# The channel product moved behind N13, the bias as a rank-1 term in a full 128-row operand

## The chip, the cores and the metric

The kernel runs on one core of one Trainium2 chip. The metric is device time in microseconds (us) of the kernel's execution, the median of several runs. A launch moves 16.8 MB of input `x` in, 16.8 MB of output out, and in between computes four stacked linear layers for 128 batches.

## The reference, cut to what matters

`x` is 128 batches of 64 channels by 512 time steps. Each layer adds its output to its input:

```python
x = x + L0(x)   # per batch b: out[d,t] = sum_c x[c,t] * w0[subject[b]][c,d] + bias[subject[b]][d]
x = x + L1(x)   # along t: x @ W_base^T + LoRA(Wt, A[e], B_w[e], Wp) * scaling[e],  e = adapter 1 of b (4 of them)
x = x + L2(x)   # per batch: out[d,t] = sum_c x[c,t] * w2[condition[b]][c,d]
x = x + L3(x)   # along t: x @ W^T + (x @ A[a]^T) @ Bm[a]^T * s[a],  a = adapter 2 of b (8 of them)
```

L0 and L2 act on the 64 channels of a batch, L1 and L3 on its 512 time steps. So for a batch the result is `L^T (x N)` plus a bias term: `L = (I + w0)(I + w2)` is a 64x64 matrix on the channels, and `N = (I + W_base^T)(I + W3^T)` plus terms of rank 16 from the adapters is a matrix on time. The channel side and the time side can be applied in either order. The bias, added after L0, becomes beta = bias (I + w2), one number per channel, times the column sums of the batch's N, one number per time step: a product of rank 1.

## The kernel before, in words

Two batches make a pair of 128 rows; there are 64 pairs (`t`), in 16 groups (`h`) of GP = 4 (`j`). All products are in f32 or in fp32r; for fp32r a value is split in a high part (a cast, `..._hi`, on ScalarE, ACT) and a low part (value minus high, `minus_hi`, line 559, on VectorE, DVE), and a product is three matmuls: high by high, high by low, low by high.

**Setup** (about the first 56 us). Weights are loaded on SP's queue, the small inputs on ACT's. TensorE (PE) builds the low-rank factors, the product N13 of the two 512x512 matrices (line 330, kept in `n13` as high and low), and the tables: `u_table` (the left low-rank factors, split, for 32 combinations of adapters) in SBUF and `r_table` (the right ones) in DRAM. The 128 matrices `w2` are gathered, get an identity added and go back to DRAM (`w2_batch`).

**One pair in the loop**, in PE's order (lines 392 to 428): `z` (four matmuls of 256 columns, line 402, of the split y with the pair's `u_sb`); twelve matmuls of 512 columns of y with N13 (line 413); in pairs 0 and 1 of a group the channel products for the next group (line 342) and in pair 0 its bias product (line 351); the channel product of the pair after next, `y = x^T L`, in f32 with four matmuls of 128 columns (line 361, `y_product`), which also puts time on the partitions; and two matmuls with the gathered low-rank rows `r_sb`, with the high and the low part of z (lines 426, 427). The last of them ends the pair's result in `out_ps`.

**Round that, per pair.** ACT: swaps the halves of z (`zx`, lines 531 and 532), copies the result of the pair before out (line 516), casts y to its high part (line 511), casts z (line 544), reads the subject of two batches from SBUF into registers (line 448, `value_load`) and copies their w0 matrices (line 454). DVE: reads the combination of two batches into registers (line 711), adds z and zx to `zw` (line 758), adds beta to y (`y_plus_beta`, line 701), gathers the pair's u matrices (line 717), makes the low part of z and of y (line 559). GpSimd (POOL): adds and masks z (`zs`, `zm`, lines 842, 844), gathers the pair's rows of `r_table` by an indirect DMA (line 815), and once a group multiplies bias and w2 (`bw_f`, line 805). Per group: low parts of w2 and bw, two evacuations of the channel products (line 689), one of beta (line 695). SP: stores every pair's output (line 254), loads x by the group of four pairs and w2 by the group.

**Order.** It is written out by hand: every engine runs its own list in order, and waits for semaphores (`need`, `wait_ge`). Two groups at each end are unrolled; six rounds of a loop hold the rest.

Of the kernel before, what the change touches and what calls it, by code (L numbers as in the profile page):

```python
# [48 lines left out]

def group_use(h, parity):

    return (h + 2 - parity) // 2


def build(nc, x, subjects, conditions, adapters, bias, w0t, w2, wbase, w3t, wt, wpt, a1t, bwt, a3t, bmt,
          scale1, scale3, out):
    r_table = nc.dram_tensor("r_table", [2 * (R1_ROWS + Q3_ROWS), T], f32).ap()
    w2_batch = nc.dram_tensor("w2_batch", [B, C * C], f32).ap()

    ctx = ExitStack()
    with ctx:
# [3 lines left out]
        def sem(name):  # L81
# [3 lines left out]
        yt_ps, z_ps, out_ps, l_ps, beta_ps = bank[0:2], bank[2:4], bank[4:6], bank[6], bank[7]  # L85
# [4 lines left out]
        wt_sb = sb("wt_sb", [128, KT, T])  # L90
        wpt_sb = sb("wpt_sb", [128, KT, T])
        a1t_sb = sb("a1t_sb", [128, KT, E1 * RK])
        bwt_sb = sb("bwt_sb", [128, KT, E1 * RK])
        a3t_sb = sb("a3t_sb", [128, KT, E3 * RK])
        q3_sb = sb("q3_sb", [128, T])
        scale1_sb = sb("scale1_sb", [128, E1])
        scale3_sb = sb("scale3_sb", [128, 1])
        bias_sb = sb("bias_sb", [NS, 2, C])
        subj_i = sb("subj_i", [NS, B], i32)
        subj_f = sb("subj_f", [NS, B])  # L100
        cond_sb = sb("cond_sb", [B, 1], i32)
        row_i = sb("row_i", [128, 1], i32)
        row_f = sb("row_f", [128, 1])
        second = sb("second", [128, 1])
        r_row = sb("r_row", [128, 3])
        r_of_a = sb("r_of_a", [128, PAIRS])
        onehot = sb("onehot", [NS, B])
        adapters_sb = sb("adapters_sb", [128, 2, B], i32)
        combo_sb = sb("combo_sb", [128, B], i32)
        r_rows = sb("r_rows", [128, PAIRS], i32)  # L110
        w0_table = sb("w0_table", [128, NS, C], f32r)

# [6 lines left out]
        q_sb = sb("q_sb", [128, KT, 2, E1 * RK])  # L119
        qn_sb = sb("qn_sb", [128, T])  # L120
        qa_sb = sb("qa_sb", [128, E3, E1 * RK])
        q3_hi = sb("q3_hi", [128, T], f32r)
        q3_lo = sb("q3_lo", [128, T], f32r)
        n13 = sb("n13", [128, KT, 2, T], f32r)
        pg_f = sb("pg_f", [128, KT, (E1 + E3) * RK])
        pg = sb("pg", [128, 2, KT, (E1 + E3) * RK], f32r)
        u_table = sb("u_table", [128, COMBOS, KT, 2, RB], f32r)


        r_f = wpt_sb[:, :, :]  # L130
        r_hi = u_table[:, 0:8, :, :, :].rearrange("p m k h r -> p (m k h r)").rearrange("p (a n) -> p a n", n=T)
        r_lo = u_table[:, 8:16, :, :, :].rearrange("p m k h r -> p (m k h r)").rearrange("p (a n) -> p a n", n=T)
        bias_cols = sb("bias_cols", [128, B])

        late = sb("late", [128, 2, GP, T])
        w2_rows = late[:, :, :, :].rearrange("p i j t -> p (i j t)")
        x_sb = [sb("x_sb0", [128, GP, T])[:, :, :], late[:, 0, :, :]]
        w0_b = [sb(f"w0_b{i}", [128, GP, 128], f32r) for i in range(2)]
        w2_f = [sb(f"w2_f{i}", [128, GP, 128]) for i in range(2)]
        w2_b = sb("w2_b", [128, GP, 2, 2, C], f32r)  # L140
        bw_f = sb("bw_f", [128, GP, 128])
        w0_f = bw_f[:, :, :].rearrange("p j n -> p (j n)").rearrange("p (s c) -> p s c", s=NS)
        bw_b = sb("bw_b", [128, GP, 128], f32r)
        l_sb = [sb(f"l_sb{i}", [128, GP, 128]) for i in range(2)]
        beta_sb = [sb(f"beta_sb{i}", [128, GP, 128]) for i in range(2)]

        r_at = [sb(f"r_at{i}", [128, 1], i32) for i in range(GP)]
        r_sb = [sb(f"r_sb{i}", [128, T], f32r) for i in range(2 * GP)]
        y_f = [sb(f"y_f{i}", [128, KT, 128]) for i in range(2)]
        y_sb = [sb(f"y_sb{i}", [128, KT, 2, 128], f32r) for i in range(2)]  # L150
# [6 lines left out]
        z_lo = [sb(f"z_lo{i}", [128, 128], f32r) for i in range(2)]  # L157
        out_sb = [late[:, 1, i, :] for i in range(GP)]


        loaded = {n: sem("loaded_" + n) for n in
                  ("bwt", "w3t", "a3t", "bmt", "wbase", "wt", "a1t", "scales", "bias", "subjects", "adapters", "cond", "w0")}
        wpt_loaded = [sem(f"wpt_loaded{i}") for i in range(2)]
        x_loaded = [sem(f"x_loaded{i}") for i in range(2)]
        w2_loaded = [sem(f"w2_loaded{i}") for i in range(2)]
        w2_first_stored = sem("w2_first_stored")
        w2_gathered, w2_plus_i, w2_stored = sem("w2_gathered"), sem("w2_plus_i"), sem("w2_stored")
# [3 lines left out]
        own_half_ready = sem("own_half_ready")  # L171
        const_ready, zeroed = sem("const_ready"), sem("zeroed")
# [3 lines left out]
        combo_ready, onehot_ready, bias_cols_ready = sem("combo_ready"), sem("onehot_ready"), sem("bias_cols_ready")  # L176
        n3_ready, q3_ready, n1_ready = sem("n3_ready"), sem("q3_ready"), sem("n1_ready")
        q_done, q_ready = sem("q_done"), sem("q_ready")
        qa_done, qa_ready = sem("qa_done"), sem("qa_ready")
# [16 lines left out]
        out_done, out_copied = sem("out_done"), sem("out_copied")

        chunks = "(k p) n -> p k n"
        x_rows = x.rearrange("b c t -> (b c) t").rearrange("(g j p) t -> g p j t", j=GP, p=128)
        out_rows = out.rearrange("b c t -> (b c) t").rearrange("(q p) t -> q p t", p=128)  # L200

        block = ctx.enter_context(nc.Block())


        @block.sync
        def _(sp):
            sp.dma_start(bwt_sb[:], bwt.rearrange(chunks, p=128)).then_inc(loaded["bwt"], 16)
            for i in range(2):
                chunk = slice(KT // 2 * i, KT // 2 * (i + 1))
                sp.dma_start(wpt_sb[:, chunk, :], wpt.rearrange(chunks, p=128)[:, chunk, :]).then_inc(wpt_loaded[i], 16)  # L210
            sp.dma_start(a3t_sb[:], a3t.rearrange(chunks, p=128)).then_inc(loaded["a3t"], 16)
            sp.dma_start(n3_sb[:], w3t.rearrange(chunks, p=128)).then_inc(loaded["w3t"], 16)
            sp.dma_start(q3_sb[:], bmt).then_inc(loaded["bmt"], 16)
            sp.dma_start(wbase_sb[:], wbase.rearrange(chunks, p=128)).then_inc(loaded["wbase"], 16)
            sp.wait_ge(loaded["wbase"], 16)
            sp.dma_start(wt_sb[:], wt.rearrange(chunks, p=128)).then_inc(loaded["wt"], 16)
            sp.dma_start(a1t_sb[:], a1t.rearrange(chunks, p=128)).then_inc(loaded["a1t"], 16)

            def fetch_w2(h, parity):

# [5 lines left out]
            def fetch_x(h, parity):  # L226
                sp.dma_start(x_sb[parity], x_rows[bass.ds(h, 1)].rearrange("o p j t -> (o p) j t")
                             ).then_inc(x_loaded[parity], 16)

# [4 lines left out]
            def store_r_table(hl, ready, r_part, q3_part):  # L234
                sp.wait_ge(ready, 5)
                sp.dma_start(r_part1[hl].rearrange("c p n -> p c n"), r_part.bitcast(f32)).then_inc(table_stored, 16)
                sp.dma_start(q3_part2[hl], q3_part[:].bitcast(f32)).then_inc(table_stored, 16)

            w2_groups = w2_batch.rearrange("(g q) (d c) -> g q d c", q=2 * GP, c=C)
# [7 lines left out]
            fetch_x(0, 0)  # L247
# [9 lines left out]
            def group(h, parity):  # L257

                for j in range(GP):
                    if j == 0 and before_end(h, 1):  # L260
                        need(sp, yt_done, GP * h)
                        fetch_x(h + 1, 1 - parity)
                    if j == 0 and before_end(h, 2):
                        need(sp, bw_f_ready, h + 1)
                        need(sp, w2_b_ready, h + 1)
                        fetch_w2(h + 2, parity)
                    if j or not isinstance(h, int) or h > 0:
                        store(GP * h + j - 1, (j - 1) % GP)

            every_group(nc, EN.SP, group)  # L270
            store(PAIRS - 1, GP - 1)
            for slot in range(GP):
                sp.wait_ge(out_stored[slot], 16 * GROUPS)

# [10 lines left out]


# [16 lines left out]

# [581 lines left out]
```

## Time and profile before

| | |
|---|---|
| median of 3 runs | 383.39 us (383.2 to 383.55) |
| span of the profiled execution | 383.3 us |
| PE busy | 353.8 us, 92% |
| PE weight loads busy | 292.3 us, 76% |
| DVE busy | 270.9 us, 71% |
| ACT busy | 184.8 us, 48% |
| POOL busy | 163.6 us, 43% |
| DMA | 66.94 MB, mean 175 GB/s |

The span is the time from the first to the last instruction of the execution that the hardware profiler recorded. The profile has no separate figure for the time of that execution; its span is 0.1 us under the median. The share of an engine says how long it was busy, not that it was what everything waited for; the chain of waits says that. Time in an answer of the trace is counted from the start of the span.

### The profile page before, as it was taken

The numbers are of one execution on the slowest core, as the hardware profiler recorded it, in microseconds if no ns is written. First come the engines' busy times: TensorE is split into PE (matmuls) and PEld (weight loads), VectorE is DVE, ScalarE is ACT, GpSimd is POOL, SyncE is SP. The second block draws the span as 40 slices with busy tenths as digits, with TensorE's granted clock in tenths as the row PEclk, the third lists the DMA queues.
The fourth block names the chain that finished last, engine by engine and source line by source line (L and its number), as shares of the span: only waits on it lengthen the run. The fifth ranks groups of instructions, "written<-read, shape, count | busy, mean of one in ns | idle before, by whom it ended". The sixth has DMA issues, their size and how long they took to land.

```text
span 383.3 us, 7678 instructions
## 1 busy us (share of the span) xinstructions
PE 353.8 (92%) x1918; PEld 292.3 (76%) x1918; DVE 270.9 (71%) x571; ACT 184.8 (48%) x502; POOL 163.6 (43%) x284
## 2 busy tenths in 40 slices
PE   7699399899999999999999999999999999999995
PEld 6466257787878787878787887878787878788883
DVE  2583578777777878777777777777778787777541
ACT  1032734655545455545363656554454555454442
POOL 1110604445454645444546454454546454444410
PEclk9899799999999999999999999999999999999999
DMA  5998981382838373645547373727372746364311
GB/s 168 312 326 278 331 273 56 114 245 83 248 110 229 106 217 135 202 126 187 168 135 221 96 236 108 244 82 246 109 246 86 213 139 211 117 198 132 118 69 62
DMA packets 46881, 66.94 MB, mean 175 GB/s; under 512 B 22024, under 2 KB 22672, under 8 KB 46608
## 3 DMA queue, kind: packets, MB, share of 16 engines
q1 hardware_dynamic: 39920, 47.46, 39.7%
q0 software_dynamic: 5264, 18.88, 15.2%
q10 hardware_dynamic: 1680, 0.40, 0.5%
q8 instruction: 7, 0.11, 0.1%
q14 instruction: 10, 0.08, 0.1%
HBM read 45.23 MB, written 21.50 MB: 174 GB/s over the span
## 4 chain that ended last, share of the span: by engine, by line
PE 66%; DVE 14%; ACT 6%; issue 5%; DMA 3%; ACTq 3%; DVEq 1%; SPq 0%; POOLq 0%; POOL 0%
PE bank L413 34%; PE bank L361 11%; PE bank L402 9%; DVE y_sb L559 8%; PE bank L426 3%; DMA n_sb<-w3t 3%; PE bank L427 3%; DVE y_f L701 3%; ACTq L448 3%; ACT y_sb L511 2%; ACT zx L532 2%; PE bank L330 1%; PE bank L310 1%; PE bank L342 1%; ACT z_hi L544 1%
## 5 line engine op out<-in xcount | busy, mean ns | idle before, releaser
L413 PE MATMUL bank<-n,y_sb 128*128 128x512 f32 x768 | 188.9, 395 | 0.0
L413 PEld LDWEIGHTS bank<-n,y_sb 128*128 128x128 f32 x768 | 140.3, 188 | 28.1
L842 POOL TENSOR_TENSOR zs<-zw 128x128 f32<-128x128 f32 x64 | 29.5, 460 | 159.1 <-DVE zw L758 159.1
L531 ACT COPY zx<-bank 64x256 f32<-64x256 f32 x64 | 23.7, 370 | 132.8 <-PE bank L402 132.8
L758 DVE TENSOR_TENSOR zw<-bank,zx 128x256 f32<-128x256 f32 x64 | 27.2, 425 | 64.7 <-ACT zx L532 64.4
L815 POOL DMA_INDIRECT r_sb<-r_table,r_at x64 | 65.0, 1016 | 11.4 <-issue 2.8
L559 DVE TENSOR_TENSOR y_sb<-y_f,y_sb 128x512 fp32r<-128x512 f32 x64 | 65.3, 1021 | 0.0
L402 PEld LDWEIGHTS bank<-y_sb,u_sb 128*128 128x128 f32 x256 | 37.8, 188 | 24.0 <-issue 16.3
L402 PE MATMUL bank<-y_sb,u_sb 128*128 128x256 f32 x256 | 42.4, 287 | 13.2 <-DVE y_sb L559 13.1
L511 ACT CAST y_sb<-y_f 128x512 fp32r<-128x512 f32 x64 | 39.8, 621 | 20.7 <-DVE y_f L701 20.7
L717 DVE CAST u_sb<-u_table 128x256 fp32r x128 | 48.3, 420 | 0.0
L701 DVE TENSOR_TENSOR y_f<-bank,beta_sb 128x512 f32<-128x512 f32 x64 | 43.5, 680 | 1.5 <-PE bank L361 1.5
L516 ACT COPY late<-bank 128x512 f32<-128x512 f32 x64 | 37.5, 586 | 2.7 <-PE bank L427 1.1
L361 PEld LDWEIGHTS bank<-l_sb,x_sb 128*128 128x128 f32 x256 | 33.0, 191 | 2.5 <-issue 1.0
L361 PEld LDWEIGHTS bank<-l_sb,late 128*128 128x128 f32 x256 | 33.0, 191 | 1.9
L361 PE MATMUL bank<-l_sb,late 128*128 128x128 f32 x256 | 33.7, 275 | 0.0
L361 PE MATMUL bank<-l_sb,x_sb 128*128 128x128 f32 x256 | 33.7, 275 | 0.0
L844 POOL TENSOR_TENSOR zm<-zs,own_half 128x128 f32<-128x128 f32 x64 | 30.8, 482 | 5.0
L454 ACT CAST w_b<-w_table 128x64 fp32r x128 | 24.7, 240 | 13.3 <-issue 13.3
L426 PE MATMUL bank<-r_sb,z_hi 128*128 128x512 f32 x64 | 30.6, 477 | 0.5 <-DVE z_lo L559 0.5
L559 DVE TENSOR_TENSOR z_lo<-zm,z_hi 128x128 fp32r<-128x128 f32 x64 | 18.7, 293 | 15.7 <-ACT z_hi L544 15.7
L689 DVE TENSOR_REDUCE l_sb<-bank 64x128 f32<-64x256 f32 x64 | 26.7, 417 | 1.4 <-PE bank L342 1.0
(88 smaller groups left out, 330.2 us busy)
## 6 DMA issues: line engine op xcount, KB each, us to landing
out<-late SPq DMA_DIRECT2D x64, 256.0 KB, 2.0
x_sb<-x SPq DMA_DIRECT2D x8, 1024.0 KB
late<-x SPq DMA_DIRECT2D x8, 1024.0 KB
w_f<-w_batch SPq DMA_DIRECT2D x32, 128.0 KB, 6.5
r_table<-u_table SPq DMA_DIRECT2D x2, 1024.0 KB, 6.2
w_batch<-late SPq DMA_DIRECT2D x1, 1792.0 KB, 11.8
wpt_sb<-wpt SPq DMA_DIRECT2D x2, 512.0 KB, 6.0
n_sb<-w3t SPq DMA_DIRECT2D x1, 1024.0 KB, 11.7
```

Source lines behind the costliest of these rows:

```text
L361: last = nc.tensor.matmul(yt_ps[j % 2][:, cols(k)], x_sb[parity][:, j, cols(k)], l_sb[parity][:, j, :], start=True, stop=True)
L402: last = nc.tensor.matmul(z_ps[even][:, 0:256], u_sb[even][:, k, :, :, :].rearrange("p h b r -> p (h b r)"), y_sb[even][:, k, :, :].rearra ...
L413: nc.tensor.matmul(out_ps[even][:, :], y_sb[even][:, k, yp, :], n13[:, k, np_, :], start=(k == 0 and yp == 0 and np_ == 0), stop=False)
L426: nc.tensor.matmul(out_ps[even][:, :], z_hi[even][:, :], r_sb[parity * GP + j][:, :], start=False, stop=False)
L511: nc.scalar.copy(y_sb[even][:, :, 0, :], y_f[even][:, :, :]).then_inc(y_hi_ready, 1)
L516: nc.scalar.copy(out_sb[slot], out_ps[even][:, :]).then_inc(out_copied, 1)
L559: return nc.vector.tensor_tensor(out_lo, value, hi.bitcast(f32), ALU.subtract)
L701: nc.vector.tensor_tensor(y_f[j % 2][:, :, :], yt_ps[j % 2][:, :].rearrange("p (k n) -> p k n", k=KT), beta_sb[parity][:, j:j + 1, :].to_b ...
L717: nc.vector.tensor_copy(u_sb[even][:, :, :, b, :], u_table[:, bass.ds(combos[b], 1), :, :, :].rearrange("p o k h r -> p (o k) h r")).then_ ...
L815: nc.gpsimd.indirect_dma_start(r_sb[parity * GP + j][:, :].bitcast(f32), None, r_table_rows, bass.IndirectOffsetOnAxis(ap=r_at[j][:, 0:1], ...
L842: nc.gpsimd.tensor_tensor(zs[even][:, :], zw[even][:, 0:128], zw[even][:, 128:256], ALU.add).then_inc(zs_ready, 1)
L844: nc.gpsimd.tensor_tensor(zm[even][:, :], zs[even][:, :], own_half[:, :], ALU.mult).then_inc(zm_ready, 1)
```

## The change

What it does:

- The host gives x already transposed (`xt`, time on the partitions), and each weight matrix laid out by partition. SP's wait on `wbase` ahead of the last two weight loads is gone.
- In a pair, x itself is split (`x_high` on ACT, `x_low` on DVE) and meets N13 and `u_sb`. The result g, in PSUM, is split in turn (`g_high`, `g_low`), and the channel product comes last: three fp32r matmuls of 512 columns with the split L (`l_hl`), one pair later. `y_product`, `y_plus_beta` and the casts of y go.
- z runs one pair ahead of its use.
- The second matmul of z reads only 64 rows (`z_lo` is 64 rows, `r_sb[...][0:64]`).
- The bias is one more matmul of 512 columns: six rows (three terms for each of two batches) in tiles of 128 rows of which the rest is zero. The column sums of N and beta are computed once in the setup for all 128 batches, stored in DRAM, and loaded back in two pieces per group (`fetch_bias`). The product of bias and w2 in the loop (POOL), its casts, its low part, its product (line 351) and its evacuation go.
- x is loaded per pair instead of per group.

The core of the diff:

```diff
 # PE, a pair
-                    need(pe, y_ready, t + 1)
-                    need(pe, u_ready, 2 * (t + 1))
...
+                    if j < GP - 1 or before_end(h, 1):
+                        z_product(t + 1, 1 - even, (j + 1) % GP)
+                    need(pe, g_ready, t - 1)
                     for k in range(KT):
-                        for yp, np_ in ((0, 0), (0, 1), (1, 0)):
-                            nc.tensor.matmul(out_ps[even][:, :], y_sb[even][:, k, yp, :], n13[:, k, np_, :],
+                        for xp, np_ in ((0, 0), (0, 1), (1, 0)):
+                            nc.tensor.matmul(g_ps[even][:, :], x_hl[j][:, k, xp, :], n13[:, k, np_, :],
...
-                        y_product(h, parity, j + 2, 0)
...
+                    nc.tensor.matmul(g_ps[even][:, :], z_hi[even][:, :], r_sb[parity * GP + j], start=False, stop=False)
+                    nc.tensor.matmul(g_ps[even][:, :], z_lo[even][:, :], r_sb[parity * GP + j][0:64, :],
+                                     start=False, stop=True).then_inc(g_done, 1)
+                    if j:
+                        bias_and_l_product(t - 1, 1 - even, j - 1, parity, h)
...
+            def bias_and_l_product(t, even, j, parity, h):
+                need(pe, out_copied, t - 1)
+                if j % 2 == 0:
+                    need(pe, bias_loaded[j // 2], 32 * (h + 1))
+                nc.tensor.matmul(out_ps[even][:, :], beta_rows[j // 2][bias_tile, j % 2, :], sum_sb[j // 2][bias_tile, j % 2, :],
+                                 start=True, stop=False)
...
+                need(pe, g_ready, t + 1)
+                for lp, gp in ((0, 0), (0, 1), (1, 0)):
+                    last = nc.tensor.matmul(out_ps[even][:, :], l_hl[parity][:, lp, j, :], g_hl[even][:, gp, :],
+                                            start=False, stop=(lp == 1))
+                last.then_inc(out_done, 1)
 # ACT, a pair
                         subjects_of_pair = load_subjects(h + 2, j)
+                    if not isinstance(h, int) or t >= 1:
+                        g_high(t - 1, 1 - even)
+                    if not isinstance(h, int) or t >= 2:
+                        copy_out(t - 2, even, (j + 2) % GP, h - 1 if j < 2 else h)
+                    if more:
+                        z_swap(t + 1, 1 - even)
+                    if j < 2 or before_end(h, 1):
+                        x_high(t + 2, (j + 2) % GP, h + 1 if j < 2 else h + 2)
...
                         pair_w0(subjects_of_pair, parity, j)
+                    if j == 2 and before_end(h, 1):
+                        l_high(h + 1, 1 - parity)
+                    if j == 3 and before_end(h, 2):
+                        w2_high(h + 2, parity)
+                    if more:
+                        z_high(t + 1, 1 - even)
 # DVE, a pair
                         combos = load_combos(t + 2)
+                    if not isinstance(h, int) or t >= 1:
+                        g_low(t - 1, 1 - even)
+                    if later:
+                        gather_u(combos, t + 2, even)
+                    if more:
+                        z_sum(t + 1, 1 - even)
+                    if later:
+                        x_low(t + 2, (j + 2) % GP)
+                    if j in (1, 2) and before_end(h, 1):
+                        evacuate_l(h + 1, j - 1)
+                    if j == 3 and before_end(h, 1):
+                        l_low(h + 1, 1 - parity)
                     if j == 3 and before_end(h, 2):
                         w2_low(h + 2, parity)
+                    if more:
+                        z_low(t + 1, 1 - even)
 # DVE, end of the setup
+            def add_prod(chunk):
+                dve.wait_ge(prod_ready, chunk + 1)
+                nc.vector.reduce_sum(beta_part[:, :, chunk],
+                                     beta_prod[:, chunk % 2, :].rearrange("p (i o) -> p o i", o=C), axis=AXIS_X
...
+            nc.vector.reduce_sum(beta_f[:, :], beta_part[:, :, :], axis=AXIS_X).then_inc(part_ready, 1)
...
+            dve.wait_ge(sum_hi_ready, 2)
+            minus_hi(sum_hl[:, 1, :], bank[7][:, :], sum_hl[:, 0, :]).then_inc(sum_ready, 1)
 # SP, between setup and loop
+            sp.wait_ge(beta_ready, 6)
+            sp.dma_start(beta_batch, beta_sb[:, :, :].bitcast(f32)).then_inc(beta_stored, 16)
+            sp.wait_ge(sum_ready, 1)
+            sp.dma_start(sum_batch, sum_hl[:, :, :].bitcast(f32)).then_inc(sum_stored, 16)
+            sp.wait_ge(beta_stored, 16)
+            sp.wait_ge(sum_stored, 16)
+            sp.wait_ge(rows_zeroed, 2)
+            for half in range(2):
+                fetch_bias(0, half)
 # POOL, a pair
-                    need(pool, zw_ready, t + 1)
-                    nc.gpsimd.tensor_tensor(zs[even][:, :], zw[even][:, 0:128], zw[even][:, 128:256], ALU.add).then_inc(zs_ready, 1)
...
+                    if j < GP - 1 or before_end(h, 1):
+                        z_mask(t + 1, 1 - even)
...
-                    if j == 1 and before_end(h, 2):
-                        bias_times_w2(h + 2, parity)
```

`z_mask` holds the two old operations `zs` and `zm`; `z_swap` is the pair of copies `zx`.

## Rows read from the trace of the kernel before

**Rows 1.** Page, chain that ended last: shares of the span by engine.
```profile
PE 66%; DVE 14%; ACT 6%; issue 5%; DMA 3%; ACTq 3%; DVEq 1%; SPq 0%; POOLq 0%; POOL 0%
```

**Rows 2.** Chain in order of time, 200 to 222 us: start, length, engine, line.
```profile
202.88 0.24 PE bank L342 x2
203.12 0.23 PE bank L351
...
211.21 2.79 PE bank L413 x12
213.99 0.89 PE bank L361 x8
214.88 0.23 PE bank L426
...
215.35 0.47 PE bank L402 x4
```

**Rows 3.** Windows, one group: bounds, length, busy time of each engine, clock, DMA.
```profile
129.07:149.42 20.35, 19.44 (x110) 16.60 (x110) 15.50 (x32) 10.71 (x30) 10.10 (x17) 1.00 0.53 167
```

**Rows 4.** Timelines of DVE and of POOL, 200 to 211 us: start, length, instruction.
```profile
203.03 0.68 DVE L559 TENSOR_TENSOR y_sb<-y_f,y_sb 128x512 fp32r<-128x512 f32 x1
203.63 0.85 DVE L689 TENSOR_REDUCE l_sb<-bank 64x128 f32<-64x256 f32 x2
206.00 0.43 DVE L758 TENSOR_TENSOR zw<-bank,zx 128x256 f32<-128x256 f32 x1 [1.52 <-ACT zx L532]
...
208.11 2.23 DVE L559 TENSOR_TENSOR y_sb<-y_f,y_sb 128x512 fp32r<-128x512 f32 x1
...
206.50 0.46 POOL L842 TENSOR_TENSOR zs<-zw 128x128 f32<-128x128 f32 x1 [2.69 <-DVE zw L758]
...
208.73 1.05 POOL L805 TENSOR_TENSOR bw_f<-w_f,bias_cols 128x512 f32<-128x512 f32 x1
209.72 0.66 POOL L811 COPY r_at<-r_rows 128x1 int32 x1
```

**Rows 5.** Timeline of ACT, 205 to 208 us.
```profile
205.22 0.37 ACT L531 COPY zx<-bank 64x256 f32<-64x256 f32 x1 [2.14 <-PE bank L402]
...
205.99 0.59 ACT L516 COPY late<-bank 128x512 f32<-128x512 f32 x1
...
207.58 0.29 ACT L544 CAST z_hi<-zm 128x128 fp32r<-128x128 f32 x1
```

**Rows 6.** Lines 448 and 711, register loads: count, min/median/max in ns.
```profile
L448 ACTq FUSED_REGOPS  x218: 46/152/181, 27.8 to 337.0; - x109
L448 ACTq TENSOR_LOAD <-subj_i x128: 271/284/2017, 27.3 to 336.7; - x128
...
L711 DVEq FUSED_REGOPS  x218: 57/190/200, 51.8 to 365.4; - x109
L711 DVEq TENSOR_LOAD <-combo_sb x128: 298/303/555, 51.2 to 365.1; - x128
```

**Rows 7.** Timeline of the weight loads round line 376, narrow windows at 34 us.
```profile
34.00 0.19 PEld L280 LDWEIGHTS bank<-a1t_sb,wt_sb 128*128 128x128 f32 x1
...
34.26 0.29 PEld L376 LDWEIGHTS bank<-onehot,bias_sb 8*128 8x128 f32 x2
34.67 0.30 PEld L330 LDWEIGHTS bank<-n_sb,wbase_sb 128*128 128x128 f32 x2
```

**Rows 8.** Timeline, end of the setup and pair 2.
```profile
58.71 0.42 DVE L758 TENSOR_TENSOR zw<-bank,zx 128x256 f32<-128x256 f32 x1
...
68.08 0.75 PE L402 MATMUL bank<-y_sb,u_sb 128*128 128x256 f32 x4 [1.38 <-DVE y_sb L559]
```

**Rows 9.** DMA issues: size of one, median us to landing.
```profile
out<-late SPq DMA_DIRECT2D x64, 256.0 KB, 2.0
...
w_batch<-late SPq DMA_DIRECT2D x1, 1792.0 KB, 11.8
...
w_batch<-late SPq DMA_DIRECT2D x1, 256.0 KB, 4.5
```

**Rows 10.** Timeline, the last copy of the kernel.
```profile
379.17 0.58 ACT L516 COPY late<-bank 128x512 f32<-128x512 f32 x1 [1.15 <-PE bank L427]
```

More of the change, by code:

```diff
@@ L130, in build @@
[L130 to L138, printed above, removed]
@@ L246, in _ @@
             store_r_table(1, r_lo_ready, r_lo, q3_lo)
-            fetch_x(0, 0)
+            for j in range(2, GP):
+                fetch_x(j, j)
             fetch_w2(1, 1)
@@ new lines, in _ @@
+            pe.wait_ge(n13_ready, 1)
+            z_product(0, 0, 0)
+            channel_products(0, 0, 1)
+            pe.wait_ge(qn_ready, 1)
+            for k in range(KT):
+                pe.wait_ge(n13_ready, k + 1)
+                for part in range(2):
+                    nc.tensor.matmul(bank[7][:, :], ones_r[:, :], n13[:, k, part, :], start=(k == 0 and part == 0), stop=False)
+            nc.tensor.matmul(bank[7][:, :], pick_e[0:64, :], qn_sb[0:64, :], start=False, stop=False)
+            pe.wait_ge(pick_a_ready, 1)
@@ L392, in group @@
+            nc.tensor.matmul(bank[7][:, :], pick_a[:, :], q3_sb, start=False, stop=True).then_inc(sum_done, 1)
             def group(h, parity):
@@ L426, in group @@
[L426 to L428 removed]
             every_group(nc, EN.PE, group)
+            bias_and_l_product(PAIRS - 1, 1, GP - 1, 1, GROUPS - 1)
         @block.scalar
@@ L744, in _ @@
-            gather_u(first_combos[1], 1)
-            w2_low(1, 1)
-            n13_low(3)
-            bw_low(1)
+            for t in range(2):
+                gather_u(load_combos(t), t, t)
+            x_low(0, 0)
+            add_prod(6)
+            n13_low(3)
+            x_low(1, 1)
+            dve.wait_ge(v_ready, 4)
+            dve.wait_ge(own_a_ready, 1)
+            dve.wait_ge(picked_done, 1)
+            nc.vector.scalar_tensor_tensor(pick_a[:, :], bank[4][:, 0:B], v3_col[:, 0:1], own_a[:, :], ALU.add, ALU.mult
+                                           ).then_inc(pick_a_ready, 1)
@@ new lines, in _ @@
+            z_sum(0, 0)
+            evacuate_l(0, 1)
+            add_prod(7)
+            l_low(0, 0)
+            w2_low(1, 1)
+            z_low(0, 0)
+            dve.wait_ge(part_ready, CHUNKS)
+            nc.vector.reduce_sum(beta_f[:, :], beta_part[:, :, :], axis=AXIS_X).then_inc(part_ready, 1)
+            dve.wait_ge(part_ready, CHUNKS + 1)
+            dve.wait_ge(place_ready, 5)
+            for half, mine in ((slice(0, C), in_even[:, 0:1]), (slice(C, 2 * C), place_f[:, 2:3])):
+                for term in range(2):
+                    nc.vector.tensor_scalar(beta_sb[:, term, half], beta_f[:, :], mine, None, ALU.mult).then_inc(beta_ready, 1)
@@ L822, in _ @@
                 list_r(j, j)
-            pool.wait_ge(bias_cols_ready, 1)
-            bias_times_w2(0, 0)
+            pool.wait_ge(bias_gathered, 16)
+            pool.wait_ge(w2_plus_i, 1)
+            for chunk in range(CHUNKS - 2):
+                multiply(chunk)
             pool.wait_ge(r_at_ready, GP)
```

657 lines of the change are left out of this document (352 added, 305 removed).

## The prediction, made before the changed kernel was run

> **What bounds the kernel now.** I read the page's chain first: PE has 66% of it and DVE 14% [rows 1], so it is PE's list with something that returns and stops it. The chain in order of time gives PE's prices as distances between starts: twelve N13 matmuls 2.79 us, so 0.2325 each, the f32 channel product 0.89, one low-rank matmul 0.23, z 0.47, channel products 0.24, bias product 0.23 [rows 2]. A pair is 2.79 + 0.89 + 2 x 0.2325 + 0.48 = 4.62; a group is 4 x 4.62 + 2 x 0.24 + 0.23 = 19.2. The windows show 20.35 for a group at full clock [rows 3]. The missing 1.15 is one stall: at pair 1 of each group the low part of y takes 2.23 us instead of 0.68, while POOL multiplies bias and w2 [rows 4]. Pair 2 waits for it (1.38 us on PE in the first group [rows 8]). The stalled operation ends 0.55 after POOL's, about the time of its own work, so one of the two waits for the other whole; and POOL's next copy, at 209.72, takes 0.66 and ends just after DVE's. So the two engines take turns, an operation at a time.
>
> **The change, PE.** Removed per pair: the f32 product, 0.89; per group 0.23. Added: three matmuls for L and one for the bias, 4 x 0.2325 = 0.93. N13, z and the low-rank matmuls keep their price, if the 64-row matmul costs no more than a 128-row one. A pair is then 18 x 0.2325 + 0.48 = 4.67, a group 4 x 4.67 + 0.48 = 19.2: nothing won from the work itself. The stall of 1.15 goes with the POOL multiply, and z, one pair early, no longer hangs on it.
>
> **The 64-row matmul.** The trace has one change of row count, line 376, 8 rows between matmuls of 128. Weight loads there follow each other every 0.115 in the lists at both sides. The load of line 376 comes 0.26 after the one before it (34.00 to 34.26), so 0.145 late; its second load should have been at 34.37, and the next 128-row load came at 34.67, 0.185 late beyond 0.115 [rows 7]. Other waits stand in front of both places, so zero is one end. In the new loop every pair goes from 128 to 64 rows and back: 0.33 per pair by these rows. With 512 columns the weight load (0.115 apart) would lie open too, up to 0.42. I take 0.33: it is the nearest row, and both gaps show a weight load that could not be drawn ahead. A pair is 5.0, a group 4 x 5.0 + 0.48 = 20.5.
> The Trainium skill, TensorEngine Tiling (Array Packing), Key Properties, says that a change of tiling mode drains TensorE, and lists 64 rows as a mode of its own; by that the price is real, by a rule that it costs nothing the group would be 19.2.
>
> **The change, the other engines.** Call S the start of `z_sum` in a pair. Before, `zs` starts at S + 0.50 and z_hi at S + 1.58 [rows 4, 5]. Now DVE has `x_low` (two inputs in SBUF, like the low part of y) right behind `z_sum`, beside POOL's `zs` and `zm`. If they take turns as in rows 4, x_low gets in between them, and z_hi is late by about 0.3: S + 1.9. Then ACT goes on: two register loads at 0.28 + 0.15 + gaps = 0.54 each [rows 6] = 1.1, g_high 0.5, copy_out 0.5, two zx 0.77 to the next `zw` [rows 5]. That is a ring: 1.9 + 1.1 + 1.0 + 0.77 = 4.77 per pair. DVE's side: z_low at S + 2.2, loads 2 x 0.61 [rows 6], then g_low (which must wait for g_high to S + 3.6) 0.60, the two copies of u 0.5: 4.7, the same. In pair 2 l_high waits for the second evacuation (0.85 [rows 4], behind x_low: S + 2.4) and stands in front of z_high: 0.7 more. Against PE's pairs of 4.91 (0 and 1, with channel products) and 4.67 a group in the ring is 4.9 + 4.9 + 5.5 + 4.8 = 20.1, without turns 19.2. At PE's 20.5 the ring is just hidden. ACT and DVE have room in sum: DVE gains g_low 0.60 per pair, loses y_plus_beta 0.60, and both were at 10.7 and 15.5 of 20.35 us [rows 3].
> The Trainium skill, SBUF — State Buffer, Who interferes with whom, says that a DVE operation with two SBUF inputs and a GpSimd operation that reads SBUF exclude each other, and that the one issued first holds the other up; the 2.23 us in rows 4 agree.
>
> **The setup.** Before, DVE gets to the first `zw` at 58.71 and pair 2 starts at 68.08 [rows 8]. DVE is the long list there. Added to it: eight `add_prod` reductions of 512 (0.6 to 0.85 each, by l_sb and y_sb in rows 4) 5, beta_f and six small ones 1.8, v_pick and the picks 2, low part of the sums 0.6, low parts of l and of x for low parts of y 1; removed: bias columns, beta, two bw_low, two y_plus_beta, 3.7. Net 6.7, so the sums are ready at about 65.4. Better packed weight loads come before a part that DVE's new order delays again; I give them nothing. Then three steps in a row that did not exist: store of 768 KB (256 KB took 4.5, 1792 KB 11.8 [rows 9], so 6), two issues and a load like a 256 KB one (1.0 + 2.0), and only then the bias of pair 0, in PE's pair 1; behind it L's three matmuls and a channel product, 1.1. Pair 2 starts at 65.4 + 6 + 3 + 1.1 = 75.5, say 75, 7 later than before (2 to 10).
>
> **The sum.** From pair 2 at 75: two pairs 10.0; 14 groups x 20.5 = 287.0; three pairs of the last group 15.0; so pair 63 starts at 387.0. Its tail: N13 and low rank 2.79 + 0.80, end of a matmul 0.17, g_high 0.58, g_low 0.69, L's three matmuls 1.1 with their end, the copy 0.58, and from there to the end 3.55 (383.3 - 379.75 [rows 10]): 10.1. Together 397.1 as span; the profiled execution is 383.3 against a median of 383.39, so 397 also as median.
>
> **Rivals.**
> - *Faster.* The gap at line 376 came from its waits, and x_low and POOL's small operations do not hold each other up. Then the group is PE's 19.2: 75 + 9.3 + 14 x 19.2 + 14.0 + 9.8 = 377. It decides below a group of about 19.6, where 14 groups win back the 7 us of the setup. For it: rows 2 leave no gap in PE's 128-row list; the 0.68 in rows 4 ran beside an indirect DMA of POOL unharmed. Against it: rows 4 and 7.
> - *The ring without the tile price*: 75 + 9.8 + 14 x 20.1 + 14.4 + 9.8 = 390. For it: rows 4; every part of it is measured. The z wait on POOL would be what the page shows.
> - *Heavier.* The change of rows costs 0.42 and up, or l_low and w2_low also stand in POOL's way: 20.9 to 21.2 per group, 403 to 408. For it: 512 columns instead of 128.
> - *The bias rows are not what they say*: if rank-1 matmuls of zero rows were slower than others, 0.1 us a pair would be 6 us. No row speaks for it.
>
> **How the numbers follow.** Forecast (group about 20.5, pair 2 at 75) 0.42, with its own range 391 to 402; ring alone 0.22; heavier 0.16; faster rival 0.18; in between the last and the ring, near 383, 0.02. The range: it leaves out some of the heavy end and some of the fast one, 380 to 407. Under 0.2%, 0.8 us, this kernel's runs tell nothing. Faster 0.18, the same 0.02, slower 0.80.
>
> **What would show it.** Right: in the chain, PE's pair of 5.0 with the weight load of z_lo and that of the bias matmul each beginning only where the matmul before ends; one group 20.3 to 20.9 by windows; pair 2 starting near 75 behind a wait for the bias load; no 2.23 us operation on DVE; x_low longer than 0.69 or zm longer than 0.46. Wrong: distances of 0.2325 right through z_lo (the tile price), zs and zm unmoved beside x_low (the turns), bias there before PE asks (the setup).

## The result, and the profile after

The changed kernel takes 414.54 us (median of 4 runs, 414.31 to 415.05) against 383.29 (382.61 to 383.55) on the same chip: a ratio of 1.082, 95% interval 1.080 to 1.084. Slower was the right sign; 397 was 17.5 us too little, and the range ended at 407. The profiled execution has a span of 413.0.

The page after: span and engines, then the chain that ended last by engine and by line. [Rows 1] had PE 66% here.

```profile
span 413.0 us, 7738 instructions
PE 388.8 (94%) x1670; PEld 282.3 (68%) x1670; DVE 255.6 (62%) x580; ACT 223.8 (54%) x568; POOL 181.6 (44%) x279
...
issue 17%; ACT 17%; PE 14%; DVE 14%; ACTq 14%; POOL 14%; DMA 5%; DVEq 4%; POOLq 0%
ACTq L475 11%; POOL zm L921 7%; PE bank L445 7%; POOL zs L919 6%; DMA l_sb<-w0t 5%; ACT out_sb L515 4%; DVE zw L729 4%; DVEq L736 4%; ACT zx L502 3%; DVE l_sb L712 3%; ACT zx L501 3%; ACT x_hl L497 2%; ACT z_hi L506 2%; PE bank L407 2%; DVE beta_part L748 1%
```

PE is busier than before and yet has only 14% of the chain. Its place is taken by a circle (the ring of the prediction) through ACT's register loads (line 475), ACT, DVE and POOL. Windows of one group, columns as in [rows 3] (20.35 us there, PE busy 19.44, DVE 15.50, ACT 10.71):

```profile
206.77:228.21 21.44, 21.09 (x94) 15.54 (x93) 13.69 (x30) 13.12 (x34) 10.54 (x17) 1.00 0.54 162
```

Over the whole loop the mean group went from 20.13 to 21.41 (starts of the N13 matmuls, pair 3 to pair 63). That mean hides two things: in the middle of the loop groups of 21.45 and 21.75 alternate, and the last two, which prepare less for groups to come, take 20.7 and 20.2. PE's timeline of one pair, from z to z, with what stands ahead of it, which answers to [rows 2] and [rows 7]: the N13 matmuls keep their 2.79 for twelve, and the places round z_lo and the bias have opened.

```profile
200.78 0.71 PE L324 MATMUL bank<-x_hl,u_sb 128*128 128x256 f32 x4 [0.17 <-issue]
...
205.23 0.86 PE L407 MATMUL bank<-g_hl,l_hl 128*128 128x512 f32 x3
206.43 0.50 PE L385 MATMUL bank<-w_b 128*128 128x256 f32 x2 [0.34 <-DVE l_sb L712]
206.77 0.66 PE L324 MATMUL bank<-x_hl,u_sb 128*128 128x256 f32 x4
207.27 2.96 PE L445 MATMUL bank<-n,x_hl 128*128 128x512 f32 x12
210.06 0.40 PE L449 MATMUL bank<-r_sb,z_hi 128*128 128x512 f32 x1
210.39 0.49 PE L450 MATMUL bank<-r_sb,z_lo 64*128 64x512 f32 x1
210.81 0.50 PE L401 MATMUL bank<-sum_sb,beta_rows 128*128 128x512 f32 x1
211.15 0.86 PE L407 MATMUL bank<-g_hl,l_hl 128*128 128x512 f32 x3
211.84 0.64 PE L324 MATMUL bank<-x_hl,u_sb 128*128 128x256 f32 x4
```

From z_hi to z_lo 0.33, to the bias 0.42, to L 0.34: three distances that are 0.2325 between matmuls of 128 rows. That is 0.39 us a pair, the tile price (what a change of the row count costs). The weight loads show the cause of each gap; z_lo's begins only at 210.39, not 0.23 behind z_hi's:

```profile
209.83 0.19 PEld L449 LDWEIGHTS bank<-r_sb,z_hi 128*128 128x128 f32 x1
210.39 0.18 PEld L450 LDWEIGHTS bank<-r_sb,z_lo 64*128 64x128 f32 x1 [0.37 <-issue]
210.81 0.19 PEld L401 LDWEIGHTS bank<-sum_sb,beta_rows 128*128 128x128 f32 x1 [0.24 <-issue]
```

The timeline has a second thing. z starts at 200.78, 206.77, 211.84, 216.90 and 222.22, so the pairs of this group are 5.99, 5.07, 5.06 and 5.32. Two of them hold a channel product of 0.23 beside 5.06; only the first is over that, by 0.70, and it lies at line 385, which starts 1.20 behind L instead of 0.70, waiting until DVE has copied the channel products before out of PSUM (their evacuation, line 712). The waits of the whole run (us in total, times, longest):

```profile
ACT g_hl L510 <- issue: 49.1, 55, 1.5
...
ACT l_hl L520 <- DVE l_sb L712: 23.9, 16, 1.6
...
PEld bank L385 <- DVE l_sb L712: 9.2, 12, 0.8
...
PE bank L385 <- DVE l_sb L712: 4.8, 13, 0.8
PE bank L324 <- DVE x_hl L596: 4.8, 3, 4.4
```

The circle itself, first ACT, then DVE, then POOL, where [rows 4 to 6] stood for it:

```profile
205.95 0.30 ACT L506 CAST z_hi<-zm 128x128 fp32r<-128x128 f32 x1 [0.96 <-POOL zm L921]
207.29 0.59 ACT L510 CAST g_hl<-bank 128x512 fp32r<-128x512 f32 x1 [1.04 <-issue]
207.77 0.59 ACT L515 COPY out_sb<-bank 128x512 f32<-128x512 f32 x1
208.39 0.37 ACT L501 COPY zx<-bank 64x256 f32<-64x256 f32 x1
208.77 0.37 ACT L502 COPY zx<-bank 64x256 f32<-64x256 f32 x1
...
211.55 0.62 ACT L520 CAST l_hl<-l_sb 128x512 fp32r<-128x512 f32 x1 [1.48 <-DVE l_sb L712]
212.07 0.29 ACT L506 CAST z_hi<-zm 128x128 fp32r<-128x128 f32 x1
```

```profile
209.17 0.42 DVE L729 TENSOR_TENSOR zw<-bank,zx 128x256 f32<-128x256 f32 x1 [0.17 <-ACT zx L502]
209.82 0.93 DVE L596 TENSOR_TENSOR x_hl<-x_f,x_hl 128x512 fp32r<-128x512 f32 x1 [0.22 <-ACT x_hl L497]
210.67 0.85 DVE L712 TENSOR_REDUCE l_sb<-bank 64x128 f32<-64x256 f32 x2
```

```profile
209.74 0.46 POOL L919 TENSOR_TENSOR zs<-zw 128x128 f32<-128x128 f32 x1 [2.45 <-DVE zw L729]
210.27 0.78 POOL L921 TENSOR_TENSOR zm<-zs,own_half 128x128 f32<-128x128 f32 x1
```

Add it up from z_hi at 205.95: 1.34 to g_high (z_high's own 0.30, then 1.04 with two register loads), 0.48, 0.62, 0.38 and 0.40 to zw at 209.17, and 1.88 over POOL to the end of zm at 211.05, where z_hi could start again: 5.10. PE's own pair is 5.07 (206.77 to 211.84). In pair 2 l_high stands in front of z_hi and waits 1.48 for an evacuation that stands behind x_low: z_hi comes 6.12 after the one before it. Over a group z_hi goes from 200.89 to 222.34: 21.45, and PE, whose own list would be 4 x 5.06 + 2 x 0.23 = 20.7, follows it by way of the evacuation, which stands on DVE behind the circle's x_low. In every second group g_high stands 1.45 behind z_high's end instead of 1.04 (at 197.16, 240.35 and 283.53, once in each round of the loop, which holds two groups); that is the 0.3 between 21.45 and 21.75.

### The profile page after: what moved, and what is told of

Same layout as the page of the kernel before. It is cut to its first block, busy times and chain, and to the rows that moved or that the text cites. A ratio compares the mean times of both kernels' runs of the same rounds, so it can differ in the third digit from the quotient of the medians.

```text
span 413.0 us, 7738 instructions
## 1 busy us (share of the span) xinstructions
PE 388.8 (94%) x1670; PEld 282.3 (68%) x1670; DVE 255.6 (62%) x580; ACT 223.8 (54%) x568; POOL 181.6 (44%) x279
## 4 chain that ended last, share of the span: by engine, by line
issue 17%; ACT 17%; PE 14%; DVE 14%; ACTq 14%; POOL 14%; DMA 5%; DVEq 4%; POOLq 0%
ACTq L475 11%; POOL zm L921 7%; PE bank L445 7%; POOL zs L919 6%; DMA l_sb<-w0t 5%; ACT out_sb L515 4%; DVE zw L729 4%; DVEq L736 4%; ACT zx L502 3%; DVE l_sb L712 3%; ACT zx L501 3%; ACT x_hl L497 2%; ACT z_hi L506 2%; PE bank L407 2%; DVE beta_part L748 1%
## 5 line engine op out<-in xcount | busy, mean ns | idle before, releaser
L445 PE MATMUL bank<-n,x_hl 128*128 128x512 f32 x768 | 189.7, 395 | 0.0
L445 PEld LDWEIGHTS bank<-n,x_hl 128*128 128x128 f32 x768 | 139.8, 188 | 29.6
L596 DVE TENSOR_TENSOR g_hl<-bank,g_hl 128x512 fp32r<-128x512 f32 x64 | 44.3, 692 | 80.5 <-ACT g_hl L510 79.1
L510 ACT CAST g_hl<-bank 128x512 fp32r<-128x512 f32 x64 | 37.5, 586 | 53.3 <-issue 49.1
L596 DVE TENSOR_TENSOR x_hl<-x_f,x_hl 128x512 fp32r<-128x512 f32 x64 | 52.5, 820 | 9.9 <-ACT x_hl L497 9.0
L407 PE MATMUL bank<-g_hl,l_hl 128*128 128x512 f32 x192 | 55.3, 396 | 0.0
L324 PE MATMUL bank<-x_hl,u_sb 128*128 128x256 f32 x256 | 42.8, 290 | 5.4 <-DVE x_hl L596 4.8
L324 PEld LDWEIGHTS bank<-x_hl,u_sb 128*128 128x128 f32 x256 | 37.1, 190 | 10.0 <-issue 7.0
L497 ACT CAST x_hl<-x_f 128x512 fp32r<-128x512 f32 x64 | 39.7, 620 | 1.5
L515 ACT COPY out_sb<-bank 128x512 f32<-128x512 f32 x64 | 37.9, 592 | 3.4 <-PE bank L407 3.4
L450 PEld LDWEIGHTS bank<-r_sb,z_lo 64*128 64x128 f32 x64 | 11.7, 183 | 23.6 <-issue 23.6
```

What stands on the lines that cost most here:

```text
L324: last = nc.tensor.matmul(dst, lhs(k), rhs(k), start=(k == 0), stop=(k == KT - 1), **flags)
L407: last = nc.tensor.matmul(out_ps[even][:, :], l_hl[parity][:, lp, j, :], g_hl[even][:, gp, :], start=False, stop=(lp == 1))
L445: nc.tensor.matmul(g_ps[even][:, :], x_hl[j][:, k, xp, :], n13[:, k, np_, :], start=(k == 0 and xp == 0 and np_ == 0), stop=False)
L450: nc.tensor.matmul(g_ps[even][:, :], z_lo[even][:, :], r_sb[parity * GP + j][0:64, :], start=False, stop=True).then_inc(g_done, 1)
L497: nc.scalar.copy(x_hl[j][:, :, 0, :], x_f[j][:, :, :]).then_inc(x_hi_ready, 1)
L515: nc.scalar.copy(out_sb[slot], out_ps[even][:, :]).then_inc(out_copied, 1)
```

## Experiments

The kernel before took 383.2 to 383.4 beside each of them. Times are medians of 4 runs (of 9 or 10 in experiments 6 to 8), with the lowest and the highest; ratios, with a 95% interval, are to that kernel.

**1. z_lo in 128 rows.** The tile price alone taken away. DVE's `z_low` makes all 128 rows too.

```
-        z_lo = [sb(f"z_lo{i}", [64, 128], f32r) ...]      matmul(..., r_sb[...][0:64, :])
+        z_lo = [sb(f"z_lo{i}", [128, 128], f32r) ...]     matmul(..., r_sb[...])
```

> The changed kernel with one edit: the second low-rank matmul takes all 128 rows of z_lo and r_sb again, so no matmul of the loop changes the row count. In the changed kernel's trace the distances of starts round it are 0.33, 0.42 and 0.34 us where 128-row matmuls stand at 0.2325 each: 0.39 per pair, 25 us over 64 pairs. Theory PE (the tile price bounds the loop): a pair falls from 5.06 to about 4.7, a group from 21.4 by up to 1.6, the kernel to about 390. Theory ring (z_sum, zs, zm, z_high, register loads, g_high, copy_out, z_swap and back to z_sum, 5.06 per pair and 6.1 in the pair with l_high): a group stays at 21.2 to 21.4 and the kernel at 411 to 414, with PE waiting instead; the distances at z_lo still fall to 0.23.

411.94 us (410.95 to 412.21), 1.075 [1.072, 1.077]. PE's timeline:

```profile
199.66 0.71 PE L324 MATMUL bank<-x_hl,u_sb 128*128 128x256 f32 x4 [1.06 <-DVE x_hl L596]
...
203.00 0.39 PE L449 MATMUL bank<-r_sb,z_hi 128*128 128x512 f32 x1
203.23 0.39 PE L450 MATMUL bank<-r_sb,z_lo 128*128 128x512 f32 x1
203.46 0.39 PE L401 MATMUL bank<-sum_sb,beta_rows 128*128 128x512 f32 x1
203.69 0.86 PE L407 MATMUL bank<-g_hl,l_hl 128*128 128x512 f32 x3
205.29 0.51 PE L385 MATMUL bank<-w_b 128*128 128x256 f32 x2 [0.74 <-DVE l_sb L712]
```

All three distances are 0.23 again, so the 64 rows were the cause of the gaps. But 14 groups of 1.56 did not come back: PE now waits 1.06 for x_low and 0.74 for the evacuation. The circle did not notice. z_high on ACT:

```profile
204.81 0.30 ACT L506 CAST z_hi<-zm 128x128 fp32r<-128x128 f32 x1 [0.95 <-POOL zm L921]
210.93 0.29 ACT L506 CAST z_hi<-zm 128x128 fp32r<-128x128 f32 x1
```

From here it comes after 6.12, 5.16, 5.09 and 5.06, in the changed kernel after 6.12, 5.17, 5.10 and 5.06, though PE's own pair is now 4.67. So the circle runs at its own length and does not take it from PE. The middle groups are 21.4 and 21.75 as before; the 2.6 us come from the last two groups, the setup and the tail.

**2. ACT's order.** The register loads move from between z_hi and g_high to just ahead of the copies that need them, `copy_out` from in front of zx to behind it.

```
-                    if before_end(h, 2):
-                        subjects_of_pair = load_subjects(h + 2, j)
 ...
-                    copy_out(t - 2, ...)       # ahead of z_swap
 ...
+                    copy_out(t - 2, ...)       # behind z_swap
 ...
+                        pair_w0(load_subjects(h + 2, j), parity, j)
```

> The changed kernel with ACT's list reordered and nothing else: the two register loads stand just ahead of the copies that need them (behind x_high) and copy_out stands behind z_swap. That takes 1.3 us (loads) and 0.6 us (copy_out) out of the ring and leaves PE's list and the tile price as they are. Theory PE: pairs stay at 5.06, a group falls only by the stall of PE at the channel product (0.8), to 20.6, the kernel to about 403. Theory ring: the same, since PE's own 5.06 is then the next bound; but with z_lo at 128 rows as well (the next kernel) it would go on to 19.2. If neither holds (something in DVE's order), the group stays above 21.

402.83 us (402.37 to 403.31), 1.050 [1.048, 1.053]. PE has 84% of the chain (66% in the kernel before), and is busy for the whole of a group of 20.68:

```profile
196.37:217.05 20.68, 20.68 (x95) 15.51 (x93) 13.01 (x31) 13.23 (x36) 11.03 (x17) 1.00 0.58 168
```

So in the group of 21.44 the circle cost the changed kernel 0.76 us on top of PE's own list. PE's list with the tile price is 20.68, where I had said 20.5.

**3. Both.**

> Both edits: z_lo with 128 rows, and ACT's loads and copy_out moved out of the ring. If ring and tile price are two bounds of almost the same height, only both together bring the loop down: a group of about 19.2 to 19.6, 2 us less than in the changed kernel, the kernel at 382 to 388. If DVE's ring (z_low, register loads, g_low, gather, z_sum) takes over, about 4.9 per pair, a group is about 20 and the kernel about 394.

387.53 us (387.07 to 388.5), 1.012 [1.009, 1.015], group 19.61:

```profile
199.35:218.96 19.61, 19.44 (x94) 15.82 (x92) 12.43 (x30) 12.70 (x35) 10.50 (x17) 1.00 0.59 176
```

One edit gives 2.6, the other 11.7, both together 27.0. A group is as long as the longer of two limits, the circle (21.4) and PE's list with the tile price (20.68), and each edit lowers only one of them. With both lowered a third one shows: the chain has DVE at 35%, DVE's register loads (line 734) at 15% and PE at 8%, and every second group is 20.1, the others 19.6. The mean group, 19.64, is all the same shorter than before's 20.13, and from the z at the head of pair 2 to the N13 of pair 63 the loop is 7.4 us shorter. What is left is the setup, 8.5 longer (that z at 76.58 against 68.08 of [rows 8]), and a tail longer by 0.9.

**4. The tile price in the kernel before.** z_lo in 64 rows, nothing else.

> The kernel before with one edit alone: z_lo is 64 rows and meets 64 rows of r_sb (the product of two low parts on the other 64 rows is left out, as in the changed kernel). PE bounds that loop, so a price of changing the row count must show in full: with the 0.39 us per pair measured in the changed kernel's trace, 25 us in all, about 407; if half of it hides in the stall of each group, 390 to 400. If 64 rows cost nothing by themselves, 383.

391.26 us (390.42 to 391.77), 1.021 [1.019, 1.024]. Pairs without a stall are 5.01 (210.07 to 215.08 below) instead of 4.62:

```profile
210.07 0.74 PE L402 MATMUL bank<-y_sb,u_sb 128*128 128x256 f32 x4
...
214.25 0.48 PE L426 MATMUL bank<-r_sb,z_hi 128*128 128x512 f32 x1
214.66 0.49 PE L427 MATMUL bank<-r_sb,z_lo 64*128 64x512 f32 x1
215.08 0.74 PE L402 MATMUL bank<-y_sb,u_sb 128*128 128x256 f32 x4
```

The two distances, 0.41 and 0.42 for 0.2325, make 0.37 of the 0.39 a pair. That is 1.56 a group, but the mean group grew by 0.5 only (20.13 to 20.66). Pair 1 with its channel product is 5.24 here (184.11 to 189.35, and 204.84 to 210.07), and no low part of y takes 2.23 any more: the mean of all 64 is 0.68 against 1.02, and those in the stretch from 184 to 210 are like this one.

```profile
203.03 0.68 DVE L559 TENSOR_TENSOR y_sb<-y_f,y_sb 128x512 fp32r<-128x512 f32 x1
```

The stall of [rows 4] went, but not because the two operations moved apart: in all 14 groups that have the multiply, the low part of y starts 0.61 ahead of it, in the kernel before (208.11 and 208.73, taking 2.23) as here (208.51 and 209.12, taking 0.68). What decides between them so closely no run here shows; one difference just ahead is DVE's `z_low`, now of 64 rows and 0.01 shorter. The tile price is 1.56 a group, the stall gives back about 1.

**5. The bias on six rows.** Experiment 3 with the bias matmul reading its six rows, not a tile of 128.

```
-   matmul(out_ps[even], beta_rows[...][bias_tile, ...], sum_sb[...][bias_tile, ...])
+   matmul(out_ps[even], beta_rows[...][bias_at, ...], sum_sb[...][bias_at, ...])
```

> The kernel with both edits (z_lo at 128 rows, ACT's loads and copy_out out of the ring; 387.5 us, a group of 19.6) and one more: the bias matmul takes only the six rows that hold something, instead of 128 rows with 122 of zeros. It then stands as a 6-row matmul between matmuls of 128 rows. If the price at z_lo belongs to the change of row count, it comes back here, 0.39 to 0.42 us per pair, and the kernel goes to 405 to 412; if it was something of z_lo alone, the time stays at 387 to 388.

404.63 us (403.13 to 405.64), 1.057 [1.054, 1.060], group 20.7 against 19.61:

```profile
204.68 0.40 PE L450 MATMUL bank<-r_sb,z_lo 128*128 128x512 f32 x1
205.00 0.49 PE L401 MATMUL bank<-sum_sb,beta_rows 6*128 6x512 f32 x1
205.42 0.96 PE L407 MATMUL bank<-g_hl,l_hl 128*128 128x512 f32 x3
```

0.32 before it, 0.42 behind it, and the three L matmuls to the next line 0.81 (200.13 to 200.94) instead of 0.70: 0.39 a pair, as in the pairs themselves (5.06 against 4.67). Six rows cost what 64 do, and the full operand of zeros saves 17 us in this kernel. The zeros themselves are free (0.23 in experiment 1), which closes my last rival.

**6. The setup's w0.** Experiment 3 with DVE's first use of w0 behind the additions for `r_f`. The chain of the changed kernel up to 40 us is mostly one row, the load of w0 on ACT's queue:

```profile
4.94 21.64 DMA l_sb<-w0t
```

> The kernel with both edits (387.5 us) and DVE's addition to w0 put back behind the four r_f additions, as in the kernel before. In the changed kernel DVE waits 7.8 us for w0, which lands at 26.6 us, ahead of qn_sb and r_f. Theory: r_f and with it n13 and the stored table come up to 5 us earlier, but the list that ends the setup hangs on later things too, so 2 to 5 us come through: 382 to 385. Rival: the sums and the bias load set the first pairs anyway, then 387.

384.13 us (383.73 to 385.04), 1.003 [1.002, 1.005]. The z of pair 2 starts at 73.11 instead of 76.58. DVE's list of the changed kernel (first fence) stood 7.81 us at this load; in experiment 6 (second) the additions fill most of it:

```profile
26.60 1.39 DVE L675 TENSOR_TENSOR l_sb<-l_sb,ident 64x512 f32<-64x512 f32 x2 [7.81 <-DMA l_sb<-w0t]
```

```profile
26.63 1.39 DVE L679 TENSOR_TENSOR l_sb<-l_sb,ident 64x512 f32<-64x512 f32 x2 [1.16 <-DMA l_sb<-w0t]
```

**7. x_low and l_high out of the circle.** Experiment 6, with x_low behind z_low on DVE and l_high behind z_high on ACT.

> As the kernel before this one, with two more edits: on DVE x_low stands behind z_low, out of the way of POOL's zs and zm; on ACT l_high stands behind z_high. Theory: zs and zm fall back to 0.46 us each, z_high comes 0.3 earlier, the pair with l_high loses its extra 0.7, and PE is the bound alone: a group of 19.2, 6 to 8 us less than the kernel without the two edits, 375 to 379. Rival: x_low is now late for PE's next z product, and every pair waits 0.1 to 0.3 for it: 380 to 390.

383.79 us (383.3 to 384.93), 1.002 [1.000, 1.003]: a miss. zs and zm are back at 0.46 wherever x_low stood beside them (a zs beside l_low still takes 0.77), so those turns do come from x_low. But the mean group fell only from 19.65 to 19.54: each is 19.65 now, where every second one was 20.1. DVE's w2_low, in front of x_low in pair 3, waits 0.92 for w2_high, which ACT now does later, and PE waits 0.29 for x_low. And in the setup, where x_low comes too late for pair 2's z, PE waits 2.06.

**8. w2_low behind x_low** too.

> As the kernel with x_low behind z_low and l_high behind z_high (383.8 us), with one more edit: DVE makes the low part of w2 behind x_low instead of in front of z_low. In that kernel's trace DVE waits 0.92 us for w2_high in pair 3 of each group, x_low comes late and PE's next z product waits for it; its groups are 19.65 where PE's list alone is 19.2. Theory: the wait leaves PE's way, a group is 19.2, 6 us less, 376 to 379. Rival: another wait of the same size stands behind it, 382 to 384.

381.35 us (380.81 to 382.36), 0.995 [0.994, 0.997]: better than the kernel before, less so than expected. PE is busy for the whole group:

```profile
201.04:220.41 19.37, 19.37 (x93) 15.74 (x93) 12.27 (x31) 13.11 (x34) 9.41 (x17) 1.00 0.58 173
```

19.37 is 0.2 above my "faster" rival's 19.2, and without its premise on the 64 rows; PE's own distances without the tile price are 4 x 4.67 + 2 x 0.23 = 19.14, and no run here takes the 0.23 between them apart. What the expectation missed is the setup: pair 2's z at 74.92, of which 1.90 is PE waiting for x_low.

**9. The changed kernel with x_low behind z_low**, and nothing else.

> The changed kernel (414.5 us) with x_low behind z_low on DVE and nothing else. If turns on the shared way cost the ring 0.3 us or more per pair, the ring falls from 5.06 to 4.75 and is below PE's 5.06; the stall of PE at the channel product shrinks since the evacuation comes 0.6 earlier: a group of 20.5 to 20.9, the kernel at 400 to 407. If the turns cost nothing, 414, or more where x_low comes late for PE.

405.46 us (404.33 to 405.69), 1.057 [1.055, 1.060]. Group 20.76: PE's own list but for 0.08. Pair 2's z starts 1.5 later than in experiment 2 (79.05 against 77.56), with a wait of 1.65 for x_low in the setup.

**10. The changed kernel with the evacuation in front of x_low** (pairs 1 and 2).

> The changed kernel with the evacuation of the channel products in front of x_low on DVE, in pairs 1 and 2, and nothing else. In the changed kernel PE waits 0.8 us per group for that evacuation and l_high waits 1.5 for its second half. If those waits made the group 21.4 instead of 20.6, they shrink by 0.6 each and the kernel comes to 402 to 408; if the ring carries the loss whatever the evacuation does (x_low late instead), 411 to 415.

402.99 us (402.74 to 403.19), 1.051 [1.048, 1.054], group 20.68. In pair 1 it takes x_low away from zs and zm as well (both 0.46), so it does not tell the wait for the evacuation from the turns. Experiments 2, 9 and 10 each shorten the circle or the wait for the evacuation at another place, and all three end at PE's 20.68 to 20.76. So each of them alone is worth the whole 0.76 a group, and none of the three places is the one cause.

**11. The kernel before, POOL's multiply behind DVE's low part.** The stall of [rows 4], taken out by one wait.

```
+                        need(pool, y_ready, t + 2)
```

> The kernel before, where POOL's multiply of bias and w2 waits until DVE has made the low part of y of the next pair (y_ready at t + 2), and nothing else. Theory of turns: the 2.23 us operation falls to 0.69, PE's stall of 1.15 per group goes, 14 groups at 19.2: 366 to 369. Rival: the stall comes from the gather's descriptors or the copies beside it and stays, 383; or the multiply, now later, holds up another thing, 375 to 383.

367.10 us (366.43 to 367.54), 0.958 [0.954, 0.961]. The best of all. One group, and the two operations of [rows 4] that took 2.23:

```profile
203.81:222.98 19.17, 19.17 (x111) 16.66 (x109) 13.99 (x31) 10.76 (x30) 9.59 (x17) 1.00 0.57 178
```

```profile
202.78 0.68 DVE L559 TENSOR_TENSOR y_sb<-y_f,y_sb 128x512 fp32r<-128x512 f32 x1
...
207.41 0.69 DVE L559 TENSOR_TENSOR y_sb<-y_f,y_sb 128x512 fp32r<-128x512 f32 x1
```

19.17 is the 19.2 that the prediction's first part worked out for PE's work alone, and 14 groups at 1.15 less are 16.1 of the 16.3 us.

## Why the prediction missed, by its steps

- **What bounds the kernel, and what the stall is**: right: experiment 11 removes it by ordering alone and gets 16 us. Why the operation took 2.23 and not 0.68 at that distance of starts was only argued (experiment 4).
- **PE's work brings nothing**: right. Without the tile price its group is 19.37 (experiment 8) against 19.17 (experiment 11), slightly worse; I had 19.2 for both.
- **The 64-row matmul, 0.33 a pair**: right in kind, 0.06 short: 0.39, between my two ends. With it PE's list alone is 20.68 a group where I had 20.5. The Trainium skill (TensorEngine Tiling (Array Packing), Key Properties) says that changing the tiling mode drains TensorE; the weight loads that start 0.56 behind the one before, not 0.23, agree.
- **The turns, z_hi late by 0.3**: right. zm 0.78 for 0.46, x_low 0.82 on average for 0.69, and both gone when x_low moves (experiment 7). That the two operations exclude each other, as the Trainium skill says in SBUF — State Buffer, Who interferes with whom, held here. That the one issued first holds the other up is not what the starts in [rows 4] show, though I wrote that they agree: DVE's 2.23 began at 208.11, 0.62 ahead of POOL's multiply, and it was the one that ended late. What held it over those 0.62 stays open, the more since in experiment 4 the same distance of starts cost nothing.
- **The ring, 4.77 a pair and 20.1 a group, "just hidden" under PE's 20.5**: this step failed. It measured 5.10 a pair and 21.4 to 21.75 a group. Piece by piece: z_sum to z_high with the turns 1.88 (I had 1.9), z_high to g_high 1.34 (1.1), g_high to copy_out 0.48 (0.5), copy_out to zx 0.62 (0.5), the two zx 0.78 (0.77). The register loads took 1.04, no more than my 1.1. What I left out is z_high's own 0.30, which stands in front of them. The pair with l_high took 6.12 for my 5.5: the evacuation ended 2.35 behind z_sum, where I had put it (2.4), but l_high then stands 0.52 in front of z_high, so this pair is longer by 1.02 and not by 0.7. The other pairs were 5.06, 5.10 and 5.17 for my 4.9, 4.9 and 4.8, and for the longer loads once in a loop round (0.3 every second group) I had nothing. The group is the longer of ring and PE's list, as I had it; but I had the ring at 20.1 beside 20.5, and it was 21.4 to 21.75 beside 20.68. In microseconds: from the z at the head of pair 2 to pair 63's N13 the changed kernel took 326.6, experiment 2, where PE's list bounds, 314.8, and my forecast was 312. So the ring cost 11.8 and the list's own shortfall 2.8, together the 14.6 that the loop took beyond the forecast.
- **What makes PE feel the ring**: left out. I let the ring reach PE by z alone; PE's line 385 waits for the evacuation of the products before (line 712). In the group shown all of the 0.70 lies there; in every second group another 0.3 lies in front of z (5.62 for 5.32), whose weight load begins 0.20 behind the end of x_low.
- **The setup, pair 2 at 75**: 77.2, so 2.2 late, inside my 2 to 10 on top of 68, but by another road. The store of 768 KB took 3.3 us and not 6, and the bias load, which I had as the last link, stopped no one: line 401 has no wait for it in the whole run, and its first matmul starts 0.42 behind z_lo's, the tile price and no more. What I priced at nothing, the order of weight loads and DVE's list, is where time lay: DVE stood 7.81 us for w0, and moving work in front of it won 3.4 us (experiment 6).
- **The tail**: 9.2 instead of 10.1 (403.82 to 413.0). The terms that I listed add up to 10.26, not to 10.1.

The sum: 397.1, and 2.2 from the setup, 14.6 from the loop, less 0.9 from the tail: 413.0, the span. The time of that execution was 414.7, 1.7 above its span, where I had taken 0.1. Slower had 0.80, and the nearest case was "heavier", 403 to 408. Its group of 20.9 to 21.2 was to come from a dearer change of rows or from more turns with POOL; the ring itself stood in all cases at its one value, without a range of its own, and the sum at 397 leant on that value being under 20.5. The four corners of that comparison are measured: a mean group of 21.41 with both, 20.6 with the tile price alone, 21.25 with the long ring alone, 19.64 with neither.

## What to carry to other kernels

Price a circle of engines operation by operation from start to start, each operation's own time, register loads and gaps included, and where it comes within a tenth or two of the bounding engine's own pair, count it as a loss, not as hidden. Keep the row count of neighbouring matmuls equal: pad with zeros instead of cutting. And before rearranging a kernel for a stall, look whether one wait that orders the two engines which block each other removes it: here that was worth 16 us and the large change cost 31.

## What the runs showed of the hardware that I had not expected

- A matmul of 64 rows between ones of 128 costs 0.39 us for the round trip at 512 columns (changed kernel, experiment 4), and one of six rows the same (experiment 5). In the changed kernel half of it lies behind the short one (0.42 instead of 0.23), a quarter before it and a quarter one matmul later; in experiment 4 half lies before it (0.41) and half behind it (0.42). The weight load of the short one begins 0.56 behind the one before it, not 0.23.
- Two register loads on ACT (line 475: a load of 0.28 and register arithmetic of 0.15 us for each of the two) hold the engine's list for 1.04 us between two operations, and for 1.45 once in a round of the loop.
- Two loads of 128 KB (w0) on ACT's queue took 18.8 us from issue to landing (median; 21.64 for the one in the chain), beside 1 MB loads on SP's queue that took 9.5 to 16.5. In the kernel before the same two took 11.4. Which of the changed loads made the difference, no run here shows.
